# The last two chunks of a fused state-space and feed-forward layer: other banks, other buffers, another order

## The diff under test

A last chunk of 256 tokens fills only two of the four banks of `driven`. After the scan of chunk `LAST - 1` the quarters 2 and 3 of `driven` (`spare[2]`, `spare[3]`) take B's spread for the last two units and two of the hidden products of `LAST - 1`, and all four quarters are used for products of the closing. The last GELU writes into a decay buffer, so it waits for the last scan in place of the second product of `LAST - 1`. The sums of hidden values and of squares become two steps with other work between them. For the last two chunks TensorE forms only the mean of squares in a bank of its own, and VectorE subtracts the squared mean and then clamps; the sums of `LAST - 1` are copied by VectorE. The closing orders of all four engines change: on VectorE `tail_scale(LAST - 2)` comes after the last scan; on ScalarE the Ln/Exp table is loaded ahead of the back norm of `LAST`, and the tail norm of `LAST - 1` comes after the GELU of `LAST`; on TensorE the second product of `LAST - 1` comes after the hidden products of `LAST`.

```diff
@@ -148,6 +148,28 @@
         y_ps = pb("y_ps")
         side = [pb("side0"), pb("side1"), pb("side2")]
 
+
+        spare = [driven[:, k * CHUNK:(k + 1) * CHUNK] for k in range(4)]
+
+        def spread_bank(c, i):
+            return spare[i] if c == LAST and i >= 2 else side[SPREAD_BANK[i]]
+
+        def first_bank(c, k):
+            if c == LAST:
+                return (side[0], spare[0], spare[1], spare[2])[k]
+            if c == LAST - 1:
+                return (side[0], side[1], spare[2], spare[3])[k]
+            return side[FIRST_BANK[k]]
+
+        def square_bank(c):
+            return {LAST - 1: spare[3], LAST: side[0]}.get(c, side[1])
+
+        def second_bank(c):
+            return spare[0] if c == LAST else side[2]
+
+        def hidden(c):
+            return decay[:, 0].rearrange("p (k t) -> p k t", k=HC) if c == LAST else hid
+
         s_consts, s_weights = sem("consts_loaded"), sem("weights_loaded")
         s_pool, s_dve, s_pe, s_act = sem("pool_setup"), sem("dve_setup"), sem("pe_setup"), sem("act_setup")
         s_xf = [sem("xf_loaded0"), sem("xf_loaded1")]
@@ -170,6 +192,7 @@
         s_x2r, s_first, s_gelu, s_hsq = sem("x2r_ready"), sem("hidden_psum"), sem("gelu_ready"), sem("squares_ready")
         s_sums, s_sumsc, s_mean, s_m2 = sem("sums_psum"), sem("sums_ready"), sem("mean_psum"), sem("mean_squared")
         s_e2, s_clamp, s_lnt, s_rstdt = sem("tail_var"), sem("tail_var_ready"), sem("tail_ln"), sem("tail_rstd")
+        s_sub = sem("tail_var_formed")
         s_second, s_t1, s_base, s_ob = sem("ffn_psum"), sem("ffn_scaled"), sem("base_ready"), sem("result_ready")
 
         def live(c):
@@ -378,8 +401,8 @@
             result(LAST - 2)
             result_base(LAST - 1)
             back_scale(LAST)
+            result_base(LAST)
             result(LAST - 1)
-            result_base(LAST)
             result(LAST)
 
         @block.scalar
@@ -466,16 +489,19 @@
             def gelu(c):
                 if c == 0:
                     act.wait_ge(s_dve, SETUP_ALL)
-                wait(act, s_second, c)
+                if c < LAST:
+                    wait(act, s_second, c)
+                else:
+                    act.wait_ge(s_scan, UNITS * (LAST + 1))
                 for k in range(HC):
                     act.wait_ge(s_first, HC * c + k + 1)
-                    a.activation(wide(hid[:, k], c), wide(side[FIRST_BANK[k]], c), ACT.Gelu,
+                    a.activation(wide(hidden(c)[:, k], c), wide(first_bank(c, k), c), ACT.Gelu,
                                  bias=bias1[:, k:k + 1]).then_inc(s_gelu, 1)
 
             def squares(c):
                 act.wait_ge(s_gelu, HC * c + HC)
                 wait(act, s_sums, c)
-                a.activation(hid_sq[:, :, 0:width(c)], hid[:, :, 0:width(c)], ACT.Square).then_inc(s_hsq, 1)
+                a.activation(hid_sq[:, :, 0:width(c)], hidden(c)[:, :, 0:width(c)], ACT.Square).then_inc(s_hsq, 1)
 
             def copy_sums(c):
                 act.wait_ge(s_sums, c + 1)
@@ -485,6 +511,8 @@
             def mean_square(c):
                 act.wait_ge(s_mean, c + 1)
                 wait(act, s_e2, c)
+                if c == LAST:
+                    act.wait_ge(s_sub, 1)
                 a.activation(wide(mean_sq, c), wide(side[1], c), ACT.Square).then_inc(s_m2, 1)
 
             def tail_rstd(c):
@@ -566,18 +594,17 @@
             act.preload_act_table_set(GELU)
             gelu(LAST - 1)
             squares(LAST - 1)
-            copy_sums(LAST - 1)
+            act.preload_act_table_set(EXP_LN)
             back_square(LAST)
+            back_rstd(LAST)
+            act.preload_act_table_set(GELU)
             mean_square(LAST - 1)
-            act.preload_act_table_set(EXP_LN)
-            back_rstd(LAST)
-            tail_rstd(LAST - 1)
-            act.preload_act_table_set(GELU)
             gelu(LAST)
             squares(LAST)
+            act.preload_act_table_set(EXP_LN)
+            tail_rstd(LAST - 1)
             copy_sums(LAST)
             mean_square(LAST)
-            act.preload_act_table_set(EXP_LN)
             tail_rstd(LAST)
 
         @block.vector
@@ -689,7 +716,21 @@
                 dve.wait_ge(s_second, c + 1)
                 dve.wait_ge(s_rstdt, c + 1)
                 wait(dve, s_ob, c)
-                v.tensor_tensor(wide(t1, c), wide(side[2], c), wide(rstd_t, c), ALU.mult).then_inc(s_t1, 1)
+                v.tensor_tensor(wide(t1, c), wide(second_bank(c), c), wide(rstd_t, c), ALU.mult).then_inc(s_t1, 1)
+
+            def last_copy_sums(c):
+                dve.wait_ge(s_sums, c + 1)
+                dve.wait_ge(s_e2, c)
+                v.tensor_copy(wide(sums, c), wide(side[1], c)).then_inc(s_sumsc, 1)
+
+            def last_clamp(c):
+
+                dve.wait_ge(s_e2, c + 1)
+                dve.wait_ge(s_m2, c + 1)
+                dve.wait_ge(s_lnt, c)
+                v.tensor_tensor(wide(var_t, c), wide(square_bank(c), c), wide(mean_sq, c), ALU.subtract).then_inc(s_sub, 1)
+                dve.wait_ge(s_sub, c - LAST + 2)
+                v.tensor_scalar(wide(var_t, c), wide(var_t, c), 0.0, EPS, ALU.max, ALU.add).then_inc(s_clamp, 1)
 
             def drive(c, i):
                 n = UNITS * c + i
@@ -699,7 +740,7 @@
                         dve.wait_ge(s_rep[c % 2][j], half(c))
                 wait(dve, s_scan, n)
                 v.scalar_tensor_tensor(groups(driven, c),
-                                       wide(side[SPREAD_BANK[i]], c).unsqueeze(1).broadcast_to([P, JS, width(c)]),
+                                       wide(spread_bank(c, i), c).unsqueeze(1).broadcast_to([P, JS, width(c)]),
                                        col("bB")[:, i:i + 1], rep[:, c % 2, :, width(c):2 * width(c)],
                                        ALU.add, ALU.mult).then_inc(s_drive, 1)
 
@@ -753,13 +794,14 @@
             scan(LAST, 1)
             drive(LAST, 2)
             scan(LAST, 2)
-            tail_scale(LAST - 2)
             drive(LAST, 3)
             scan(LAST, 3)
+            tail_scale(LAST - 2)
             residual(LAST)
-            clamp(LAST - 1)
+            last_copy_sums(LAST - 1)
+            last_clamp(LAST - 1)
             tail_scale(LAST - 1)
-            clamp(LAST)
+            last_clamp(LAST)
             tail_scale(LAST)
 
         @block.tensor
@@ -839,7 +881,7 @@
             def spread_B(c, i, bank_read):
                 take(bank_read)
                 pe.wait_ge(s_u, c + 1)
-                mm(wide(side[SPREAD_BANK[i]], c), col("wB")[:, i * P:(i + 1) * P], wide(u[:, c % 2], c),
+                mm(wide(spread_bank(c, i), c), col("wB")[:, i * P:(i + 1) * P], wide(u[:, c % 2], c),
                    start=True, stop=True).then_inc(s_B, 1)
 
             def skip_term(c):
@@ -872,19 +914,21 @@
             def first(c, k, bank_read):
                 pe.wait_ge(s_x2r, c + 1)
                 take(bank_read)
-                mm(wide(side[FIRST_BANK[k]], c), w1c[:, k * P:(k + 1) * P], wide(x2r, c),
+                mm(wide(first_bank(c, k), c), w1c[:, k * P:(k + 1) * P], wide(x2r, c),
                    start=True, stop=True).then_inc(s_first, 1)
 
-            def hidden_sums(c, bank_read):
+            def hidden_values(c, bank_read):
                 take(bank_read)
                 pe.wait_ge(s_gelu, HC * c + HC)
-                for n in range(2):
-                    if n == 1:
-                        pe.wait_ge(s_hsq, c + 1)
-                    for k in range(HC):
-                        last = mm(wide(side[1][LANES * k:LANES * (k + 1)], c), pick_sum[:, n],
-                                  (hid, hid_sq)[n][:, k, 0:width(c)],
-                                  start=(n == 0), stop=(n == 1), skip_group_check=True)
+                for k in range(HC):
+                    mm(wide(side[1][LANES * k:LANES * (k + 1)], c), pick_sum[:, 0], hidden(c)[:, k, 0:width(c)],
+                       start=True, stop=False, skip_group_check=True)
+
+            def hidden_squares(c):
+                pe.wait_ge(s_hsq, c + 1)
+                for k in range(HC):
+                    last = mm(wide(side[1][LANES * k:LANES * (k + 1)], c), pick_sum[:, 1], hid_sq[:, k, 0:width(c)],
+                              start=False, stop=True, skip_group_check=True)
                 last.then_inc(s_sums, 1)
 
             def tail_mean(c, bank_read):
@@ -898,10 +942,16 @@
                 mm(wide(side[1], c), rep_sq[:, :], wide(sums, c), start=True, stop=False)
                 mm(wide(side[1], c), neg_ident[:, :], wide(mean_sq, c), start=False, stop=True).then_inc(s_e2, 1)
 
+            def square_mean(c, bank_read):
+
+                pe.wait_ge(s_sumsc, c + 1)
+                take(bank_read)
+                mm(wide(square_bank(c), c), rep_sq[:, :], wide(sums, c), start=True, stop=True).then_inc(s_e2, 1)
+
             def second(c, bank_read):
                 take(bank_read)
                 for k in range(HC):
```

(41 more changed lines are left out.)

## What the kernel has to compute

```python
# x: (32 sequences, 256 tokens, 128 features), float32
h = layernorm(x)
u = silu(conv3(h)); B, C = split(u @ W_bc + b_bc); dt = softplus((u @ W_dt + b_dt) @ W_dtp + b_dtp)
y[t] = sum_n C[n] * state[n, t],   state[n, t] = exp(A[n] dt) * state[n, t-1] + B[n] * h * dt   # 16 states
x = x + y + h * D
h = layernorm(layernorm(x))                       # "back" norm
h = gelu(h @ ternary(w1).T + b1)                  # 512 hidden
h = layernorm(h)                                  # "tail" norm, over the 512 hidden
x = x + h @ ternary(w2).T + b2
```

## Baseline

| | before |
|---|---|
| median of 3 runs | 521.9 us (521.76 to 523.51) |
| the profiled execution | 525.74 us, span 523.4 us |
| TensorE busy | 484.1 us (92%) |
| VectorE busy | 478.8 us (91%) |
| ScalarE busy | 467.9 us (89%) |
| GpSimd busy | 412.5 us (79%) |
| mean granted TensorE clock | 0.989 of full speed |

### Profiler output for the unedited kernel

The page is one execution under the profiler, slowest core; times in us unless marked ns, Lnnn a source line. Parts: engine busy times, 40 slices in busy tenths (PEclk is TensorE's granted clock), DMA queues, the critical chain, the costliest instruction groups (busy, mean ns, idle before and its releaser), DMA issues.

```text
span 523.4 us, 5881 instructions
## 1 busy us (share of the span) xinstructions
PE 484.1 (92%) x1736; PEld 179.8 (34%) x1736; DVE 478.8 (91%) x235; ACT 467.9 (89%) x703; POOL 412.5 (79%) x187
## 2 busy tenths in 40 slices
PE   8976678999999999999999999999999998897985
PEld 6532223233333323232333323233333323232333
DVE  4799999999999999999999999999999999999810
ACT  5789889999999999999999999999999999787574
POOL 2047689796989989797979989897979888887842
PEclk9989999999999999999999999999999999998998
DMA  3575927447282947457373838457473828350000
GB/s 113 132 149 161 194 86 136 147 78 196 45 201 80 178 128 133 142 116 188 72 182 89 191 105 154 149 96 173 86 166 77 187 80 175 110 142 30 21 20 30
DMA packets 27806, 64.64 MB, mean 123 GB/s; under 512 B 3304, under 2 KB 5136, under 8 KB 27776
## 3 DMA queue, kind: packets, MB, share of 16 engines
q1 hardware_dynamic: 27776, 64.28, 52.4%
HBM read 25.99 MB, written 4.72 MB: 59 GB/s over the span
## 4 chain that ended last, share of the span: by engine, by line
POOL 50%; issue 37%; PE 7%; DVE 3%; ACT 2%; POOLq 1%; DVEq 0%; ACTq 0%
POOL state L329 35%; POOL drive_in L316 4%; POOL x2r L335 3%; POOL ob L348 3%; POOL drive_in L321 3%; DVE state L712 2%; PE driven L777 1%; PE side L824 1%; POOL ob L342 1%; DVE driven L701 1%; POOL xr L310 1%; PE side L875 1%; PE y_ps L857 1%; PE side L904 1%; PE side L885 1%
## 5 line engine op out<-in xcount | busy, mean ns | idle before, releaser
L329 POOL TENSOR_TENSOR state<-state,C_rep 128x2048 f32<-128x2048 f32 (+1 forms) x68 | 291.4, 4286 | 63.7 <-DVE state L712 63.7
L712 DVE TENSOR_TENSOR_SCAN state<-decay,driven 128x2048 f32<-128x2048 f32 (+1 forms) x68 | 283.4, 4167 | 2.0 <-ACT decay L406 0.2
L406 ACT ACTIVATE decay<-rep,neg_a 128x510 f32<-128x510 f32 (+1 forms) x272 | 165.9, 685 | 0.0
L701 DVE SCALAR_TENSOR_TENSOR driven<-side,consts,rep 128x2048 f32<-128x2048 f32 (+1 forms) x68 | 151.7, 2231 | 6.1 <-PE side L842 0.6
L857 PE MATMUL y_ps<-state,gather 128*32 128x512 f32 (+1 forms) x544 | 79.4, 579 | 3.8 <-POOL state L329 3.8
L842 PE MATMUL side<-u,consts 128*128 128x512 f32 (+1 forms) x136 | 70.0, 597 | 5.1 <-ACT rstd_f L426 5.1
L875 PE MATMUL side<-x2r,w1c 128*128 128x512 f32 (+1 forms) x136 | 60.8, 583 | 6.4 <-DVE driven L701 3.9
L472 ACT ACTIVATE hid<-side,bias 128x512 f32<-128x512 f32 (+1 forms) x68 | 44.7, 662 | 15.7 <-PE side L875 14.2
L904 PE MATMUL side<-hid,w2c 128*128 128x512 f32 (+1 forms) x136 | 58.6, 575 | 0.0
L824 PE MATMUL side<-xr,conv_d 128*128 128x512 f32 (+1 forms) x102 | 47.4, 603 | 0.2
L310 POOL TENSOR_TENSOR xr<-xc,rstd_f 128x512 f32<-128x512 f32 (+1 forms) x17 | 20.7, 1220 | 25.3 <-ACT rstd_f L428 25.3
(11 more groups left out here) (124 smaller groups left out, 603.3 us busy)
## 6 DMA issues: line engine op xcount, KB each, us to landing
rep<-drive_in SPq DMA_DIRECT2D x60, 512.0 KB, 8.9
C_rep<-c_rows SPq DMA_DIRECT2D x60, 256.0 KB, 3.4
xf<-xT SPq DMA_DIRECT2D x15, 256.0 KB, 5.7
xb<-xT SPq DMA_DIRECT2D x15, 256.0 KB, 4.7
outT<-ob SPq DMA_DIRECT2D x15, 256.0 KB, 7.9
rep<-drive_in SPq DMA_DIRECT2D x8, 256.0 KB, 4.7
C_rep<-c_rows SPq DMA_DIRECT2D x8, 128.0 KB, 2.8
consts<-cols SPq DMA_DIRECT2D x1, 512.0 KB, 3.9
```

The source lines that it names most:

```text
L329: g.tensor_tensor(h, h, wide(C_rep[:, c % 2, i], c).unsqueeze(1).broadcast_to([P, JS, width(c)]), ALU.mult).then_inc(s_gate, 1)
L406: last = a.activation(starts(groups(decay[:, n % DECAYS], c)[:, j]), starts(wide(rep[:, c % 2, j], c)), ACT.Exp, scale=neg_a[:, JS * i + j ...
L701: v.scalar_tensor_tensor(groups(driven, c), wide(side[SPREAD_BANK[i]], c).unsqueeze(1).broadcast_to([P, JS, width(c)]), col("bB")[:, i:i + ...
L712: v.tensor_tensor_scan(state[:, n % STATES, 0:size], decay[:, n % DECAYS, 0:size], driven[:, 0:size], 0.0, ALU.mult, ALU.add).then_inc(s_s ...
```

## Measured

Change in run time: -1.1%.

| | before | after |
|---|---|---|
| median, the runs of one comparison (5 each) | 523.51 us | 518.52 us (516.98 to 519.01) |
| ratio after / before | | 0.9891, 95% interval 0.9864 to 0.9917 |
| the profiled execution | 525.74 us, span 523.4 us | 517.42 us, span 515.4 us |
| the closing (below) | 38.32 us | 31.86 us |

What follows compares the result with a forecast made beforehand. VectorE sets the pace until the last scan, then a chain of short handovers between engines; the last second product starting 4.7 us earlier, off 521.9, gives 517.2 us, range 515.7 to 519.2.

Steps and rivals of the forecast that it cites:

- The scaling behind the last scan: VectorE: the 0.61 us wait for the second product and 0.69 us scaling move behind the last scan, ending it about 1.2 us earlier.
- The back norm: Last chunk: centring between the halves of the sums, table loaded before; x2r at about 503.2 instead of 506.21, 3.0 us earlier.
- GELU: Last chunk: hidden products ahead of 3.60 us of second product; GELU 5 us earlier, near 505, sums of squares only 3 us.
- The second product of the last chunk: Tail norm, TensorE: directly follows the mean of squares, starting near 512.5 instead of 517.23 us, 4.7 us earlier.
- The product's own 2.80 us: Last second product on TensorE: its 2.80 us hides the two VectorE variance steps, Ln and Exp; output follows as before.
- strongest risk: Closing, TensorE: more gaps lower the granted clock, some 4 us of products double to 8, about 521.2 us; same time 0.07.

## Afterwards

### Why the prediction held, and the step that missed

The closing is the stretch from the addition of x2 (the input plus the scan's result) of the last chunk but one, the milestone, to the end of the span: 38.32 us before, 31.86 us after, 6.46 us gained in the profiled executions. The median went from 523.51 to 518.52 us, ratio 0.9891 (0.9864 to 0.9917). The forecast was a gain of 4.7 us, from 521.9 to 517.2 us, with a range up to 519.2. That the medians moved by 4.99 us, so near to 4.7, is in part luck, as the last parts of this section show: the sum left out a gain of the clock, and the closing gained more than the medians.

**The main cause is TensorE's order.** The second product of the last chunk but one used to stand ahead of the hidden products of the last chunk, and now stands behind them, so that it runs while ScalarE does GELU, the squares and a table load. With that one order put back the kernel took 522.93 us against 518.52 us, and the closing 37.48 us against 31.86. With the order put back and idle products that kept the clock at full, the closing took 35.00 us: 3.14 us is the order, 2.48 us the half clock that came with its longer wait. The order works together with ScalarE's new one, which was not put back alone. In the kernel before, ScalarE's list had the Ln and Exp of the last chunk but one and a table load ahead of the last GELU; the load ran from 508.07 to 509.35 us and GELU began at 509.96. By these times TensorE's order alone could have brought GELU forward by 0.61 us at most.

**Each step of the sum.**

- *The scaling behind the last scan: forecast 1.2 us earlier.* Measured, the last scan ended 11.43 us after the milestone before and 10.33 after, 1.10 us earlier. Right. With the scaling put back between the scans of the new kernel the closing took 33.71 us, 1.85 us more, all of which reached the end, since every later step of TensorE's list stood behind the last scan.
- *The back norm: forecast 3.0 us earlier, with the centring between the two halves of the hidden sums and the Ln/Exp table loaded before.* Its scaled result x2r came 3.52 us earlier. The table load was not quite out of the way: x2 was in hand and the centring started 14.25 us after the milestone, but the square of it waited until the load ended at 15.35. It cost little, because the sums of squares ran on TensorE meanwhile.
- *GELU: forecast 5 us earlier, and 3 us of that left at the sums of squares, as the second product of the chunk before, a table load and that chunk's Ln and Exp come between.* Measured 5.54 and 3.63. Right in form, but of the three it was the second product that held the sums back: TensorE worked on it from 503.91 to 507.51 us, and the squares it then summed had been ready since 505.67. The Exp ended at 508.27 us, and ScalarE then still waited 0.30 us for the sums.
- *The second product of the last chunk: forecast to start 4.7 us earlier.* It started 5.66 us earlier. The variance on VectorE, which lets the product follow the mean of squares at once, is worth 1.12 us by itself: with TensorE's subtraction put back for the last chunk the closing took 32.98 us. Another 0.78 us of it is the clock: with the idle products the kernel before started this product at 31.37 instead of 32.15 us behind the milestone.
- *The product's own 2.80 us: forecast unchanged, with the two steps of variance, Ln and Exp hidden behind it.* This is the step that missed. The 2.80 us was a figure of a low clock, 0.50 as the product began and 0.68 over its stretch, and the step took it for the cost of the work. After the change the same product took 1.89 us, and the Exp of this chunk's tail norm ended at 511.92 us, as the product did: the two now tie.

**The clock, in the wrong direction.** The prediction saw the granted clock as its strongest risk: more gaps, half the clock, some 4 us lost and no gain. It went the other way, and where the clock did fall in the rewritten kernel, with the old order put back, it cost 2.48 us. In the kernel before, TensorE was at 64% (1.28 of 2.0 us) and then 58% busy between 512 and 516 us, with no wait over 0.66 us there, and the granted clock then stood at 0.50 as the second product began at 517.23 us. The trace of the kernel before has it: a mean clock of 0.81 over the last 11.4 us. Idle products in those gaps, and nothing else, took 1.64 us off the closing of the kernel before. So the 6.46 us are 1.64 us of clock and 4.82 us that the rewritten closing is worth when both kernels run at full clock. The forecast of 4.7 us is near the second, but two misses meet in it. It was counted from a start of the second product that the clock had already made 0.78 us late, to a start at 512.5 us, 27.42 us behind the milestone, where 26.49 was measured, 0.93 us earlier.

The Trainium skill, "TensorE: Matmul & The Clock Gate", Part 1, says that the clock is at half by default and that activity releases it, with two levels, 1.2 and 2.4 GHz. On the levels the trace agrees: these stretches stand at 0.50 and 1.00 or at a mean of the two.

**What stays open.** The parts overlap: at full clock they cost 3.14, 1.12 and 1.85 us when put back one by one, 6.11 in all, against 4.82 for the whole. Of the 3.52 us at x2r, 2.42 are not the earlier scan; ScalarE's new order and the split of the hidden sums, among other changes, go with them, and neither was put back alone. The closing gained 6.46 us and the medians 4.99: the profiled execution of the kernel before (525.74 us) was slower than its five runs (521.76 to 524.57 us), and that of the kernel after (517.42 us) was among its faster ones. How the closing of the other executions went is not known. The clock's fall was read in one profiled execution of each kernel. That it falls in every run is not shown. Of the ten runs with the second product put back in its old place, eight took 522.87 to 523.10 us and two 520.01 and 520.18 us, near the 520.68 us of the run in which idle products kept the clock at full. It may be that the clock stayed up in these two; their mean clock over the whole span, 0.989 against 0.976 to 0.987, does not settle it. The order alone in the kernel before was not tried, as the last GELU wrote the tile that the second product of the chunk before still reads, and would have waited for it: the order needs the new tile.

### What to carry to other kernels

At the end of a kernel like this one, where the engines hand over in a chain, put the work of an older chunk behind the newer chunk's work in each engine's list if the newer one ends last, and give it the buffers that this needs; banks that the finished main loop leaves free are there for it. Count each step from a milestone within the stretch, not from the span. Before taking a matmul's duration from the trace, look at the granted clock of its stretch: a 2.80 us product that can take 1.89 us is a gain that any change in TensorE's gaps may bring or lose.

### What the runs showed of the hardware

ScalarE's timeline in the kernel after, around a table load:

```profile
504.61 1.06 ACT L504 ACTIVATE hid_sq<-decay 128x1024 f32<-128x1024 f32 x1
505.69 1.28 ACT L604 ACT_TABLE_LOAD   x1
506.98 0.63 ACT L521 ACTIVATE rstd_t<-var_t 128x512 f32<-128x512 f32 x1
```

- A table load took 1.28 us, and cost no more than that: the squares ended at 504.61 + 1.06 = 505.67 us, the load ran from 505.69 to 506.97 us and the Ln began at 506.98 us. The Trainium skill, "ScalarE: Activation LUTs", "What ACT_TABLE_LOAD costs", gives about 1283 ns for the load and a drain of about 1380 ns, about 2.66 us in all for every switch to another set. With the load the trace agrees; the drain does not show in it, and the measured 1.31 us from the end of the squares to the Ln decides.
- The granted clock fell without any long pause: no wait of TensorE was over 0.66 us between 511 us and its last product at 520 us in the kernel before, and the clock stood at 0.50 from 516.0 to 517.2 us. With idle products in those gaps TensorE was busy for 1.74 and 1.75 of 2.0 us, and the clock stayed at 1.00. In the kernel after it was busy for 1.42 of 2.0 us in one such stretch, and with TensorE's subtraction put back for 1.06 of 2.0 us in another, and the clock stayed at 1.00 in both.
